# Attention stage of a fused layer: three score banks and one projection bank in PSUM, instead of two and two

### What does this kernel compute?

```python
xn = _layernorm(x)
# attention: 16 heads of 128
q, k, v = xn @ Wq.T, xn @ Wk.T, xn @ Wv.T              # split into heads
q, k = layer_norm(q * gamma + beta), layer_norm(k * gamma + beta)
q = q * D ** (-0.5)
attn = where(tril, einsum('bqhd,bkhd->bhqk', q, k) ** 2, 0)
o = einsum('bhqk,bkhd->bqhd', attn, v)
z = sum(attn, axis=-1)
attention = (o / (z + EPS)).reshape(b, t, H * D) @ Wo.T
# feed-forward: 2048 -> 2 x 5632 -> 2048
gate, up = split(bit_linear(xn, gate_w, gate_norm_w), 2)
ffn = bit_linear(gate * sigmoid(gate) * up, down_w, down_norm_w)
# bit_linear: rms norm, activations rounded to 8 bits, weights to -1, 0, 1 by mean(|w|)
out = x + attention + ffn
```

### What was edited?

The stage's eight PSUM banks were two for scores, two for projections, two for outputs and two for row sums. Now scores have three, used in turn, and projections one. A score matmul waits for the read of the bank of three steps earlier instead of two. The first matmul of a projection waits for VectorE's drain of the projection right before it, instead of the one before that. And no share of a projection follows the first score step of a block: the 16 or 32 matmuls are spread over the other 7 or 3 steps.

```diff
-    s_ps = [ps(f"s_ps{i}", es_p2) for i in range(2)]
-    j_ps = [ps(f"j_ps{i}", es_p2) for i in range(2)]
+    s_ps = [ps(f"s_ps{i}", es_p2) for i in range(3)]
+    j_ps = ps("j_ps", es_p2)
...
         for i, (half, slot) in enumerate(st):
-            SHARE[len(SEQ)] = (i, len(st))
+            if i:
+                SHARE[len(SEQ)] = (i - 1, len(st) - 1)
...
                     te.wait_ge(dve.h, at["w", kind, h])
-                    if c >= 2:
-                        te.wait_ge(dve.h, at["job_out", c - 2])
+                    if c >= 1:
+                        te.wait_ge(dve.h, at["job_out", c - 1])
...
-            h, bank = n // NG, s_ps[x % 2]
-            if x >= 2:
-                te.wait_ge(act.h, at["s_read", x - 2])
+            h, bank = n // NG, s_ps[x % 3]
+            if x >= 3:
+                te.wait_ge(act.h, at["s_read", x - 3])
```

More of the change, by code:

```diff
@@ L716, in project @@
                 if kind == "k":
-                    ins = te.matmul(j_ps[c % 2][:], wkf[h % 2][:, f * 128:(f + 1) * 128],
+                    ins = te.matmul(j_ps[:], wkf[h % 2][:, f * 128:(f + 1) * 128],
                                     xv[:, j, f, :], start=(f == 0), stop=(f == 15))
                 else:
-                    ins = te.matmul(j_ps[c % 2][:], wqf[:, f * 128:(f + 1) * 128],
+                    ins = te.matmul(j_ps[:], wqf[:, f * 128:(f + 1) * 128],
                                     xv[:, 4 * half:4 * half + 4, f, 0:128], start=(f == 0), stop=(f == 15))
@@ L975, in projected @@
                 at["job_out", c] = at["k", n] = did(v.tensor_single_scalar(
-                    kT[n % 3][:], j_ps[c % 2][:], betc[:, 0:1], ALU.add))
+                    kT[n % 3][:], j_ps[:], betc[:, 0:1], ALU.add))
                 if n >= 2:
@@ L987, in projected @@
                 at["job_out", c] = at["q", h, half] = did(v.tensor_single_scalar(
-                    qT[h % 2][:, cols], j_ps[c % 2][:], betc[:, 0:1], ALU.add))
+                    qT[h % 2][:, cols], j_ps[:], betc[:, 0:1], ALU.add))
                 own()
@@ L1299, in scalar_program @@
             if kind == "t":
-                at["s_read", x] = at["wsum"] = did(sc.copy(wsum[:], s_ps[x % 2][:, 0:2]))
+                at["s_read", x] = at["wsum"] = did(sc.copy(wsum[:], s_ps[x % 3][:, 0:2]))
             elif kind == "v":
-                at["s_read", x] = did(sc.activation(lnv[:, c:c + 4], s_ps[x % 2][:, 0:4], ACT.Ln,
+                at["s_read", x] = did(sc.activation(lnv[:, c:c + 4], s_ps[x % 3][:, 0:4], ACT.Ln,
                                                     scale=1.0 / HD, bias=EPS))
@@ L1313, in scalar_program @@
                 sc.wait_ge(act.h, at["rk", n])
-                at["s_read", x] = did(sc.activation(s2[u % 4][:, 0:w], s_ps[x % 2][:, 0:w], ACT.Square,
+                at["s_read", x] = did(sc.activation(s2[u % 4][:, 0:w], s_ps[x % 3][:, 0:w], ACT.Square,
                                                     scale=rk[:, c + slot:c + slot + 1]))
```

### Where does the old version spend its time?

The page is one execution under the profiler, slowest core; times in us unless marked ns, Lnnn a source line. Parts: engine busy times, 40 slices in busy tenths (PEclk is TensorE's granted clock), DMA queues, the critical chain, the costliest instruction groups (busy, mean ns, idle before and its releaser), DMA issues.

```text
span 2778.5 us, 48372 instructions; the slowest of 8 cores (2754.3 to 2778.5 us)
## 1 busy us (share of the span) xinstructions
PE 2577.2 (93%) x13186; PEld 1208.4 (43%) x13186; DVE 1560.1 (56%) x2099; ACT 1268.1 (46%) x2254; POOL 424.8 (15%) x807
## 2 busy tenths in 40 slices
PE   4999898989999989889998997999999999799999
PEld 2455344434444444444444443444444444444444
DVE  4665144435555555555555545767776754565554
ACT  1222243335555555555555556445444533443332
POOL 0000000002222222222222233111111100011110
PEclk9999999779999999999999999999999999899999
DMA  7554766545556555555655328655555566876664
GB/s 179 166 167 144 180 191 190 159 131 172 163 171 176 159 165 170 175 156 170 177 171 171 120 89 285 229 190 190 193 192 184 193 146 190 228 237 209 213 216 161
DMA packets 184378, 498.13 MB, mean 179 GB/s; under 512 B 19136, under 2 KB 64576, under 8 KB 178240
## 3 DMA queue, kind: packets, MB, share of 16 engines
q1 hardware_dynamic: 142224, 332.49, 39.7%
q0 software_dynamic: 41904, 162.55, 19.8%
HBM read 450.92 MB, written 60.82 MB: 184 GB/s over the span
## 4 chain that ended last, share of the span: by engine, by line
PE 77%; DVE 9%; DMA 7%; issue 3%; ACT 2%; POOL 1%; SPq 0%; DVEq 0%; ACTq 0%; POOLq 0%
PE v_ps L686 14%; PE j_ps L717 11%; PE gps L802 11%; PE ups L812 11%; PE d_ps L850 11%; PE j_ps L720 4%; PE s_ps L742 3%; DMA wfp<-gwt_r 3%; PE o_ps L764 3%; PE z_ps L766 3%; PE wops L828 3%; DMA wfp<-dwt_r 1%; DMA hgr<-hgscr 1%; DVE wst L952 1%; DVE wmean L954 1%
## 5 line engine op out<-in xcount | busy, mean ns | idle before, releaser
L1314 ACT ACTIVATE s<-s_ps,rk 128x512 bf16<-128x512 f32 (+3 forms) x768 | 436.1, 578 | 328.0 <-PE s_ps L742 320.9
L717 PE MATMUL j_ps<-xnT,wkf 128*128 128x512 bf16 x2048 | 567.5, 386 | 1.1 <-ACT vst L1235 1.1
L686 PE MATMUL v_ps<-wvb,xnT 128*128 128x512 bf16 x2048 | 478.6, 396 | 11.5 <-DVE xnT L1014 4.5
L603 POOL TENSOR_TENSOR s<-s,maskb 128x128 bf16<-128x128 bf16 x512 | 270.5, 531 | 911.9 <-ACT s L1314 896.6
L742 PE MATMUL s_ps<-qT,kT 128*128 128x512 bf16 (+3 forms) x768 | 256.8, 334 | 79.9 <-ACT s L1314 37.5
L686 PEld LDWEIGHTS v_ps<-wvb,xnT 128*128 128x128 bf16 x2048 | 205.7, 101 | 267.3 <-issue 83.9
L802 PE MATMUL gps<-terng,xqT 128*128 128x512 bf16 x1408 | 319.8, 380 | 0.2 <-issue 0.2
L812 PE MATMUL ups<-ternu,xqT 128*128 128x512 bf16 x1408 | 318.3, 379 | 0.0
L850 PE MATMUL d_ps<-dtern,hqT 128*128 128x512 bf16 x1408 | 304.1, 379 | 2.0 <-DVE hqT L1177 2.0
L717 PEld LDWEIGHTS j_ps<-xnT,wkf 128*128 128x128 bf16 x2048 | 198.3, 99 | 192.1 <-issue 21.1
L764 PE MATMUL o_ps<-s,vt 128*128 128x512 bf16 (+3 forms) x768 | 255.4, 333 | 22.4 <-POOL s L603 20.2
(11 more groups left out here) (117 smaller groups left out, 2714.0 us busy)
## 6 DMA issues: line engine op xcount, KB each, us to landing
wfp<-gwt_r SPq DMA_DIRECT2D x176, 512.0 KB, 5.1
wfp<-gwt_r POOLq DMA_DIRECT2D x176, 512.0 KB, 4.7
wfp<-dwt_r SPq DMA_DIRECT2D x88, 512.0 KB, 4.8
wfp<-dwt_r POOLq DMA_DIRECT2D x88, 512.0 KB, 5.8
xf<-xfull SPq DMA_DIRECT2D x32, 1024.0 KB, 6.8
hgscr<-hgb SPq DMA_DIRECT2D x88, 256.0 KB, 2.6
hgr<-hgscr SPq DMA_DIRECT2D x88, 256.0 KB, 4.2
vsc<-vst SPq DMA_DIRECT2D x32, 512.0 KB, 6.8
```

The costliest lines, as they stand in the source:

```text
L603: at["mask", u] = pool.did(po.tensor_tensor(s2[u % 4][:, 0:128], s2[u % 4][:, 0:128], maskb[:, slot * 128:(slot + 1) * 128], ALU.mult))
L686: ins = te.matmul(v_ps[i % 4][:], xv[:, j, f, s * 128:(s + 1) * 128], wvb[m % 2][:, f * 512:(f + 1) * 512], start=(f == 0), stop=(f == 15))
L717: ins = te.matmul(j_ps[c % 2][:], wkf[h % 2][:, f * 128:(f + 1) * 128], xv[:, j, f, :], start=(f == 0), stop=(f == 15))
L1314: at["s_read", x] = did(sc.activation(s2[u % 4][:, 0:w], s_ps[x % 2][:, 0:w], ACT.Square, scale=rk[:, c + slot:c + slot + 1]))
```

### How fast was the old version?

| | |
|---|---|
| time, median of three (lowest to highest) | 2765.82 us (2765.15 to 3110.07) |
| profiled execution: its time, span of its slowest core | 2779.98 us, 2778.5 us |
| busy over the span: TensorE, VectorE, ScalarE, GpSimd | 93%, 56%, 46%, 15% |
| TensorE busy, 1000 to 1300 us (attention) | 272.30 of 300 us |
| granted TensorE clock, 1000 to 1300 us | 0.98 of full speed |
| DMA share, 1000 to 1300 us | 0.56 |
| chain that ended last, by engine | TensorE 77%, VectorE 9%, DMA 7% |

### Faster or slower?

Change in run time: +2.4%.

The changed kernel is slower: 1.0241 times the time of the kernel before (95% interval 1.0201 to 1.0281), and in a second measurement 1.0247 (1.0194 to 1.0300). In microseconds that is 2768 before and 2835 after (means; the profiled run after took 2835.63), some 67 us more. The forecast was 2778 us with 2815 as its upper end. The median over the first four runs of the changed kernel, 3103.33 us, is not used, since in three of them the cores of one die, or of both, ran at a lower granted clock; only runs at the high clock are compared here.

What follows compares the result with a forecast made beforehand. TensorE was taken to set the attention stage's pace, busy 272.30 of 300 us. The terms summed as 2766 - 36 + 32 + 20 = 2782 us, put at 2778 for lost time taken back, range 2742 to 2815.

Steps and rivals of the forecast that it cites:

- the drain at block starts: Start of narrow blocks (j 6, 7, next 0): TensorE loses 0.2, 0.65 and 0.5 us, in 15 heads, 20 us.
- the third bank: Score waits in blocks with j under 4, first 14 heads: each of some 56 stalls shrinks about 0.65 us, 36 us back.
- The drain between key and query projection: Blocks with j 6 and 7: query projection waits for the key projection's drain, about 1.05 us, 30 times, 32 us.
- Part of the lost time is taken back: ScalarE and the weight loads get ahead during TensorE's lost time, so 2778 us is said instead of the summed 2782.
- The chances: Whole kernel against the one before: faster by over 2% 0.04, within 2% 0.86, slower by over 2% 0.10.

### Why was the prediction wrong?

**What it said.** A third score bank shortens each wait for a score bank by 0.65 us, 56 times, 36 us back; a single projection bank costs 1.05 us between key and query projection, 30 times, 32 us, and 1.35 us per head at block starts, 20 us. In sum 2782 us, put at 2778, in a range of 2742 to 2815. It took 2835.63. It had the right mechanisms, but two of its terms were wrong by some 24 us each, in the same direction: the drain at block starts and the third bank. The share of the projection that was moved away from a block's first step, 11 us, had no price.

**The main cause** is the projection bank. With two score banks kept, the share moved and only one projection bank, the kernel took 2849 us, 1.0287 times the time before; with the share moved and two projection banks it was 1.0040 times. The difference, 0.0247 or 68 us, is the price of draining a projection with TensorE idle. The Trainium skill, Perfetto Trace Analysis, section Matmuls, says that independent matmul groups should rotate through different PSUM banks so that the draining of one overlaps the matmuls of the next; the traces agree: with two banks the key projection waited 1.1 us in all and the query projection 5.7, for its weights, and with one bank the two waited 89.7 us.

**The drain between key and query projection: right mechanism, sized a little too small.** Forecast 1.05 us each, 32 us in all. Measured 1.15 us in the timeline of one block (0.25 until VectorE starts, 0.75 for the drain, 0.15 until TensorE starts again). Over the stage the waits of the query projection for the key projection's drain are 42.1 us, of which 7.1 are one wait at the start of the stage (5.7 before, for the weights); the other 30 come to 35.0 us. The times that the forecast used (end of the last matmul 1080.14, end of the drain 1081.13) give 0.99 us, so its 1.05 had little room for TensorE's way back after the drain.

**The drain at block starts: the first step that failed.** The forecast let two scores and four output and row-sum matmuls cover the drain at the start of a block, and got 0.2, 0.65 and 0.5 us of waiting for blocks 6, 7 and the next 0, 1.35 in each head. Measured, averaged over 14 heads: 0.20 in block 3, 0.39 in block 5, 0.60 in 6, 0.87 in 7, 0.65 in the next 0, together 2.7 us. Behind a block with four score steps only two output and row-sum matmuls stand there, not four: a small step for the key norms comes right before the last score of such a block, and it has no output. The timeline at the start of block 6 shows it: one output, one row-sum and two score matmuls between two projections that are 1.15 us apart, and 0.60 us idle. The two matmuls that are missing would have covered 0.32, 0.22 and 0.11 us in blocks 6, 7 and 0, and the whole wait in block 5. In block 3 four are there, but its two scores are narrow (128 columns), so that the cover is about 0.97 us, not 1.3, an estimate from their distances from start to start. In all, the key projection waited 44.4 us for drains, where 20 were forecast.

**The third bank: the second step that failed.** Forecast was a gain of 36 us. The waits before scores fell from 79.9 to 2.8 us, but those before outputs rose from 22.4 to 87.0, so together they fell by 12.5; and the kernels with two and with three score banks beside one projection bank stand at 1.0287 and 1.0247, 11 us apart. The forecast had seen that TensorE, after one more score and its share of the projection (0.65 us), needs the late square anyway, for the output matmul. It left out that the output needs the square masked, and the score did not. In the long waits of the kernel before, TensorE went on 0.36 us after the end of the late square, in those of the changed kernel 0.82 us after it (medians): GpSimd's mask, 0.42 us, stands in between. So of the 0.65 us some 0.46 are given back, and 0.19 are left; 56 times that is 11 us, an estimate from these medians that fits what was measured. Besides, not every wait is as long as the 0.92 us of the one block that was looked at. In the first 14 heads the trace of before has 54 waits before scores, 65 us in all: 22 of them, 1.5 to 3.4 us long and all in blocks with j of 1 or 3, make 49 us, and 25 are shorter than 0.65 us.

**What ends the long waits.** They end when a late weight load arrives and ScalarE goes on. Without these loads the kernel before took 2711 us, some 55 less, and its waits before scores were 32.7 us instead of 79.9. Part of the 55 us is not waiting: without the loads the granted clock in the attention stage was 1.000 of full speed instead of 0.980, and of the 59.8 us by which the stage became shorter 43.3 are idle time of TensorE and the rest busy time. Whether a longer queue of scores would outlast such a wait was not tried; the output two steps back would need the same late square.

**The moved share** was given no price. Alone it costs 11 us (1.0040), mostly in waits before outputs (40.9 us, before 22.4); how they arise was not tested. Put back in the changed kernel it makes no measurable difference (1.0269, interval 1.0187 to 1.0351, against 1.0247): TensorE waits 35 us longer for the drains, and its waits before outputs are 33 us shorter.

**"Part of the lost time is taken back".** The forecast allowed 4 us for this, as ScalarE and the weight loads get ahead while TensorE stands. With the loads in place the change costs some 67 us, without them 91 (2802.40 against 2711; the first is a single run). So up to 24 us depend on the loads, but not all of them in the way forecast. In the attention stage, as the mean of eight cores, the added idle time is 61.1 us with the loads and 73.1 without: 12 us, in which the third bank's own gain is included. The other half is TensorE's granted clock, which the forecast did not think of: with the loads it was 0.980 before the change and 0.995 after it, without them 1.000 in both.

**The chances.** A slower result by over 2% was given 0.10. The prediction priced every drain near its least and the relief at its most, and set a range narrower than that allows.

### What carries over to other kernels?

Before a bank, or any buffer, is moved from one use to another, price both sides in full turnarounds: from the last write, through the start and the run of the drain, to the first write of the next group (1.15 us here for a drain of 0.75), at every place where the groups follow each other with less work between than that. Count the work between them in the trace, place by place: one small step without an output took away half of it here. And when a queue is deepened, look for the next instruction that needs the same late result, and for what it needs besides; if it stands one step further on, the wait only changes its name. Count such waits by length and place, not from one example.

### What was not expected of the hardware?

- The turnaround of one PSUM bank, from the end of TensorE's last matmul to the start of its next one through a 128x512 drain on VectorE, was 1.15 us by the trace, in which the ends of matmuls are modelled; of this 0.40 are not the drain itself. It is as long as five matmuls of 512 columns at 0.22 us.
- The eighth bank itself was worth little: with one bank for projections and two for scores, seven in use, the kernel took 2849 us, with the eighth as a third score bank 2836. The Trainium skill, Perfetto Trace Analysis, section Matmul Optimizations, asks to use all 8 PSUM banks; the trace agrees in direction, by 13 us. Two layouts that both use eight took 2766 us (two and two) and 2836 us (three and one), 70 us apart, of which up to 11 may be the share moved along with them.
- TensorE was less busy in the changed kernel (259.77 of the 300 us from 1000 to 1300, before 272.30), and its granted clock was not lower for it but a little higher, 0.99 against 0.98 there and 0.995 against 0.980 over the attention stage as the mean of eight cores. The mean duration of a key projection matmul went with it, 386 ns at 0.975 on the slowest core before, 381 ns at 0.993 on the slowest after, and 379 ns at 1.000 without the loads. That hides some of the cost of the added stops: TensorE's idle time in the stage grew by 61 us, and its busy time hardly changed (985.8 and 987.3 us, means of eight cores).
